# Two edge stages: loop bodies of six groups, shorter waits on a carried row, and an earlier transpose

**Profiler page.** One profiled execution on the slowest core, in us unless ns is written; L12 is line 12 of the kernel. 1 busy time (PEld: TensorE's weight loads), 2 busy tenths in 40 slices (PEclk: granted clock), 3 DMA queues, 4 the chain that ended last, 5 costly groups with the idle time before them and its releaser, 6 DMA issues. The chain is left out here.

```text
span 5446.4 us, 100807 instructions
## 1 busy us (share of the span) xinstructions
PE 4269.5 (78%) x21797; PEld 3195.2 (59%) x21798; DVE 3172.6 (58%) x8542; ACT 1855.7 (34%) x5244; POOL 2129.5 (39%) x2308
## 2 busy tenths in 40 slices
PE   0957777777777897499999667777777776999999
PEld 0534554544444896499744355555555555878777
DVE  2449899899998453001122156666666675555555
ACT  0234444444442232133233334433433431222222
POOL 2245566566653332300122346666656641111111
PEclk9979899899998997799999778778777788999999
DMA  3455555555563213311144423333333321000000
GB/s 96 138 149 165 162 166 166 163 167 167 166 167 106 84 39 130 109 36 37 64 178 178 156 76 90 91 88 92 90 90 88 90 67 45 16 13 15 13 15 11
DMA packets 231661, 541.75 MB, mean 99 GB/s; under 512 B 46655, under 2 KB 129101, under 8 KB 222573
## 3 DMA queue, kind: packets, MB, share of 16 engines
q0 software_dynamic: 112976, 348.83, 23.4%
q1 hardware_dynamic: 118429, 190.49, 10.1%
HBM read 423.60 MB, written 115.55 MB: 99 GB/s over the span
## 5 line engine op out<-in xcount | busy, mean ns | idle before, releaser
L441 POOL DMA_INDIRECT attn_KV<-kv_tab,attn_stage x832 | 836.9, 1006 | 587.3 <-PE attn_SP L556 296.5
L1789 POOL DMA_INDIRECT rel_V<-h_tab,rel_stage x832 | 835.9, 1005 | 586.3 <-PE rel_SP L1889 281.4
L556 PE MATMUL attn_SP<-attn_KV 128*128 128x264 f32 x1664 | 571.0, 438 | 296.5 <-DVE node L658 249.8
L1889 PE MATMUL rel_SP<-rel_V,rel_OH 128*128 128x264 f32 x1664 | 650.0, 515 | 183.0 <-DVE node L1960 145.9
L556 PEld LDWEIGHTS attn_SP<-attn_KV 128*128 128x128 f32 x1664 | 281.2, 201 | 522.6 <-issue 503.0
L1889 PEld LDWEIGHTS rel_SP<-rel_V,rel_OH 128*128 128x128 f32 x1664 | 352.8, 243 | 332.9 <-DVE node L1960 220.0
L543 PE MATMUL attn_QP<-node,attn_OHT 128*128 x1664 | 482.7, 420 | 56.5 <-issue 33.9
L1960 DVE TENSOR_TENSOR node<-node,rel_SP 128x264 f32 x832 | 351.1, 422 | 257.2 <-PE rel_SP L1889 122.8
L2164 ACT ACTIVATE moe_HT<-moe_HB,moe_b 128x128 f32<-128x128 f32 x800 | 228.1, 368 | 670.6 <-PE moe_HB L2181 670.6
L658 DVE SCALAR_TENSOR_TENSOR node<-node,same,attn_SP 128x264 f32 x832 | 395.8, 476 | 60.0 <-DVE attn_carry L701 21.0
L2181 PE MATMUL moe_HB<-moe_YT,moe_W 128*128 128x128 f32 x3200 | 409.9, 283 | 0.0
(11 more groups left out here) (334 smaller groups left out, 6977.9 us busy)
## 6 DMA issues: line engine op xcount, KB each, us to landing
h_tab<-pr_H SPq DMA_DIRECT2D x50, 1056.0 KB
attn_KV<-kv_tab,attn_stage POOLq DMA_INDIRECT x832
rel_V<-h_tab,rel_stage POOLq DMA_INDIRECT x832
kv_tab<-qkv_KV SPq DMA_DIRECT2D x50, 256.0 KB
attn_runs<-runs SPq DMA_DIRECT2D x52, 192.0 KB
rel_runs<-runs SPq DMA_DIRECT2D x52, 192.0 KB
Wd<-in_wd SPq DMA_DIRECT2D x8, 1024.0 KB
y_sorted<-gate_zeros SPq DMA_DIRECT2D x8, 928.0 KB
```

Source lines behind the costliest of these rows:

```text
L441: pool.indirect_dma_start(out=KV[:, i * IT + u, 0:2 * FEAT], out_offset=None, in_=d["kv_tab"][:, :], in_offset=bass.IndirectOffsetOnAxis(a ...
L556: pe.matmul(SP[u % SUMS][:, 0:NUMC], KV[:, j * IT + u, 0:P], KV[:, j * IT + u, FEAT:ROW], start=True, stop=True).then_inc(s["sums"], 1)
L1789: pool.indirect_dma_start(out=V[:, i * IT + u, :], out_offset=None, in_=d["h_tab"][:, :], in_offset=bass.IndirectOffsetOnAxis(ap=stage[:, ...
L1889: pe.matmul(SP[(j + u) % SUMS][:, 0:NUMC], OH[:, j * IT + u, :], V[:, j * IT + u, :], start=True, stop=True).then_inc(s["sums"], 1)
```

**Starting point.**

| | before |
|---|---|
| median of 3 runs | 5456.58 us (5448.0 to 5460.25) |
| profiled execution | 5448.03 us, span 5446.4 us |
| PE busy | 4269.5 us (78%) |
| DVE busy | 3172.6 us (58%) |
| POOL busy | 2129.5 us (39%) |
| ACT busy | 1855.7 us (34%) |
| L701 (carried row), attention | 52 times, 371.4 to 1736.6 us |

**Task.**

```python
# layer 1: attention over the edges
attn = jnp.einsum('ehd,ehd->eh', k[src], q[dst]) + attn_bias
m = jax.ops.segment_max(attn, dst, num_segments=n)
a = jnp.exp(attn - m[dst])
a = a / jax.ops.segment_sum(a, dst, num_segments=n)[dst]
out = jax.ops.segment_sum(v[src] * a[:, :, None], dst, num_segments=n)
...
# layer 3: one weight matrix for each of 8 relations
h_src, h_dst = h_all[edge_type, src], h_all[edge_type, dst]
scores = leaky_relu(h_src . attn_src + h_dst . attn_dst)
amax = jnp.maximum(jax.ops.segment_max(scores, dst, num_segments=n), 0.0)
w = jnp.exp(scores - amax[dst])
w = w / (jax.ops.segment_sum(w, dst, num_segments=n) + 1e-12)[dst]
out = jax.ops.segment_sum(h_src * w[..., None], dst, num_segments=n)
```

**Patch.** The loop helper is replaced by one with six periods in the loop body; three periods are still run ahead of the loop and three behind it. All five engines of both edge stages use it.

```diff
-def thirds(eng, body, periods):
-    assert periods % 3 == 0
+def periods_in_sixes(eng, body, periods):
+    assert periods % 6 == 0
     for k in range(3):
         body(k, k, 0)
-    with eng.Fori(0, periods // 3 - 2) as it:
-        for i in range(3):
-            body(it * 3 + (3 + i), i, it + 1)
+    with eng.Fori(0, periods // 6 - 1) as it:
+        for n in range(6):
+            body(it * 6 + (3 + n), n % 3, it * 2 + (1 + n // 3))
     for k in range(periods - 3, periods):
         body(k, k % 3, k // 3)
```

In the attention stage, TensorE's body turns the scores between the first two pairs of query rows:

```diff
                     dst_rows(k, i, to, 0)
-                    dst_rows(k, i, to, 1)
                     if has(g, G):
                         pe.wait_ge(s["reduced"], (g + 1) * PAIRS)
 
                         need(pe, s["rescaled"], g)
                         pe.transpose(T, ST[:, :], m.ident[:, :]).then_inc(s["st_turned"], 1)
+                    dst_rows(k, i, to, 1)
                     sum_pair(c, n, 0)
```

On VectorE, `LoopLink` makes the engine wait for each operation on the carried row as soon as it is issued. The change puts one wait ahead of the first of them, for the group before, and one ahead of the operation that reads both results. This is the attention stage's `maxima`:

```diff
                         old = carry[0:1, :, 0]
-                        link = LoopLink(dve, s["rows_f"], g, 3)
                         dve.wait_ge(s["row_sums"], 2 * g + 2)
-                        link(dve.scalar_tensor_tensor(fac[0:1, 0, :], back[0:1, 0:HEADS * IT:IT], runs[0:1, j, 0:1], old, ALU.add, ALU.max))
+                        need(dve, s["rows_f"], 3 * g)
+                        dve.scalar_tensor_tensor(fac[0:1, 0, :], back[0:1, 0:HEADS * IT:IT], runs[0:1, j, 0:1], old,
+                                                 ALU.add, ALU.max).then_inc(s["rows_f"], 1)
                         dve.wait_ge(s["most"], 2 * g + 1)
                         dve.scalar_tensor_tensor(B[:, :], runs[:, j, 2 * P:3 * P], col_l, B[:, :], ALU.add, ALU.max).then_inc(s["most"], 1)
-                        link(dve.tensor_scalar(fac[0:1, 1, :], old, FLOOR, None, ALU.max))
+                        dve.tensor_scalar(fac[0:1, 1, :], old, FLOOR, None, ALU.max).then_inc(s["rows_f"], 1)
                         dve.wait_ge(s["most"], 2 * g + 2)
                         dve.scalar_tensor_tensor(B[:, :], B[:, :], FLOOR, TB[:, :], ALU.max, ALU.subtract).then_inc(s["neg"], 1)
+                        dve.wait_ge(s["rows_f"], 3 * g + 2)
                         dve.scalar_tensor_tensor(fac[0:1, 1, :], fac[0:1, 0, :], FLOOR, fac[0:1, 1, :], ALU.max, ALU.subtract).then_inc(s["fac_in"], 1)
-                        link(dve.scalar_tensor_tensor(old, ahead[0:1, IT - 1::IT], lw[0:1, j, HEADS * IT:HEADS * IT + 1],
-                                                      row_l[:, IT - 1::IT], ALU.add, ALU.max))
+                        dve.scalar_tensor_tensor(old, ahead[0:1, IT - 1::IT], lw[0:1, j, HEADS * IT:HEADS * IT + 1],
+                                                 row_l[:, IT - 1::IT], ALU.add, ALU.max).then_inc(s["rows_f"], 1)
```

More of the change, by code:

```diff
@@ L428, in _ @@
                 sp.wait_ge(s["cleared"], 1)
-                thirds(sp, body, PERIODS)
+                periods_in_sixes(sp, body, PERIODS)
             @block.gpsimd
@@ L443, in body @@
                                                     ).then_inc(kv_in[i][u // 4], 16)
-                thirds(pool, body, PERIODS)
+                periods_in_sixes(pool, body, PERIODS)
             @block.scalar
@@ L523, in _ @@
                     to_sbuf(0, q)
-                thirds(act, body, PERIODS)
+                periods_in_sixes(act, body, PERIODS)
             @block.tensor
@@ L608, in _ @@
                     turn_masks(0, q)
-                thirds(pe, body, PERIODS)
+                periods_in_sixes(pe, body, PERIODS)
             @block.vector
@@ L746, in body @@
                             weigh(g, j, 2)
-                thirds(dve, body, PERIODS)
+                periods_in_sixes(dve, body, PERIODS)
                 dve.wait_ge(s["added"], G * IT)
@@ L2012, in maxima @@
                         dve.scalar_tensor_tensor(B[:, :], runs[:, j, P:2 * P], col_f, A[:, :], ALU.add, ALU.max).then_inc(s["most"], 1)
+                        old = carry[0:1, :, 0]
+                        dve.wait_ge(s["row_sums"], 2 * g + 2)
+                        need(dve, s["rows_f"], 3 * g)
+                        dve.scalar_tensor_tensor(fac[0:1, 0, :], back[0:1, 0:HEADS * IT:IT], runs[0:1, j, 0:1], old,
+                                                 ALU.add, ALU.max).then_inc(s["rows_f"], 1)
                         dve.wait_ge(s["most"], 2 * g + 1)
                         dve.scalar_tensor_tensor(B[:, :], runs[:, j, 2 * P:3 * P], col_l, B[:, :], ALU.add, ALU.max).then_inc(s["most"], 1)
+                        dve.tensor_scalar(fac[0:1, 1, :], old, FLOOR, None, ALU.max).then_inc(s["rows_f"], 1)
                         dve.wait_ge(s["most"], 2 * g + 2)
                         dve.scalar_tensor_tensor(B[:, :], B[:, :], FLOOR, T, ALU.max, ALU.subtract).then_inc(s["neg"], 1)
[L2018 to L2022, removed]
+                        dve.wait_ge(s["rows_f"], 3 * g + 2)
                         dve.scalar_tensor_tensor(fac[0:1, 1, :], fac[0:1, 0, :], FLOOR, fac[0:1, 1, :], ALU.max, ALU.subtract).then_inc(s["fac_in"], 1)
-                        link(dve.scalar_tensor_tensor(old, ahead[0:1, IT - 1::IT], lw[0:1, j, HEADS * IT:HEADS * IT + 1],
-                                                      row_l[:, IT - 1::IT], ALU.add, ALU.max))
+                        dve.scalar_tensor_tensor(old, ahead[0:1, IT - 1::IT], lw[0:1, j, HEADS * IT:HEADS * IT + 1],
+                                                 row_l[:, IT - 1::IT], ALU.add, ALU.max).then_inc(s["rows_f"], 1)
                 def factor(g):
```

**Forecast.** Attention was taken as bound by VectorE, the relational stage by handovers between TensorE and VectorE. The terms 21 + 15 + 16 + 10 + 10 - 5 = 67 us off 5456.58 us gave about 5390 us, range 5350 to 5430 us.

**Effect.** Slower: a run takes 0.99% more time than it did.

The change makes the kernel slower: 5514.49 us (median of 10 runs, 5484.94 to 5533.71) against 5457.16 us for the kernel before in the same measurement. The ratio is 1.0099, with a 95% interval of 1.0078 to 1.012. Ratios in this document are taken over the fast runs of both kernels, so they can differ from the quotient of the two medians, which is 1.0105 here.

What follows compares the result with a forecast made beforehand.

Steps and rivals of the forecast that it cites:

- 41 us of gain: Both stages: shorter waits on the carried row and scores turned earlier, 21 + 15 + 10 - 5 us.
- Eight turns fewer save 26 us: Loops of both stages: sixteen turns become eight, saving 8 x 2 = 16 us in attention, 8 x 1.2 = 10 us in relational.
- The rival with the longer body: Both stages: doubled body not at hand, about 1 us issue gaps in 104 periods, near 5490 us; slower had chance 0.07.
- The other engines' turns: Loops of both stages: inside the 16 and 10 us for halved turns; no separate size given per engine.
- The relational stage's turns, 10 us: Relational stage loop: 3.12 us gap at a turn, partly absorbed by other waits; eight fewer save 8 x 1.2 = 10 us.
- The gap behind the carried row, 21 and 15 us: VectorE's add behind the carried row: some 0.4 us less gap per group, 21 us in attention, about 15 us in relational.
- The scores turned earlier, 10 us: Attention: bias add waits 1.18 us for turned scores in one period of three; half counted, 17 x 0.6 = 10 us.
- Small operations among those on B, 5 us lost: Relational stage: moving the small operations costs about 0.2 us a group, mostly in slack, say 5 us.

**Why the prediction was wrong.**

The change was forecast to take 67 us off, and the kernel became 57 us slower. The main cause of the measured outcome is TensorE's loop body in the attention stage. With six periods in it, TensorE stands still for 6.9 to 8.3 us at each of seven turns back, 53.9 us in the profiled execution, before it issues the first matrix product of the next period; VectorE, which bounds the stage, waits with it, 46.8 us at these seven turns. With this one loop put back to three periods and all else changed, the ratio to the kernel before fell from 1.0099 to 1.0027; with this one loop at six periods and nothing else changed, the kernel took 1.0063 of the kernel before (1.0044 to 1.0083; medians 5584.52 against 5536.64 us). So the loop costs 0.6 to 0.9%. It is not the whole loss: the shorter waits and the earlier turn of the scores, counted at 41 us of gain, took 1.0030 of the kernel before with loops of three periods on every engine, 16 us of loss. The three parts, each measured alone, give 0.63, 0.24 and 0.09%, together 0.96 of the 0.99% of the whole change.

Point by point:

- **Eight turns fewer save 26 us.** This is the step that failed most. The prediction read a gap of 2.40 us of VectorE, once in three periods, as the price of a turn, and took that price as fixed while the body doubled. The gap is there at each of the fifteen turns back, 1.8 to 2.9 us, but in eight of them the trace names TensorE's query rows as what VectorE waits for, so it wasn't VectorE's alone to save. And for TensorE the price of a turn is not fixed. Before, the widest gap of TensorE in the attention stage is under 2.5 us, and the instruction queue q8 moves nothing from 600 to 1600 us; after, the gap is 7 to 8 us and q8 moves 53 packets of 16 KB in that stretch, some nine for each lap of about 171 us. The body of three periods stayed at hand lap after lap; that of six is fetched again. The Trainium skill bears on this in "Advanced Engine Details and Errata", section "ISA Cache", where TensorE has 128 KB for instructions, in lines of 16 KB, and the other engines 32 KB. The trace agrees with the line: 0.87 MB in 53 packets is 16.4 KB each. Nine such packets a lap are some 148 KB, more than the 128 KB, and half of it, for three periods, would be less; this is an estimate from the packets and that size, and it fits a body of three periods that is held. The packets of the other instruction queue, q14, are half of that, 8.2 KB (0.73 MB in 89). The Trainium skill's "Runtime: NRT & Kernel Launch", section "Instruction fetch mechanics", has a taken branch to a target that isn't held stall until the page has come, and the gaps of 6.9 to 8.3 us agree. That the fetch is what TensorE waits for is read from three things: gap and traffic come and go together, in three kernels with the long body and in the others without; the other engines' bodies play no part, as the gaps are there with all of them at three periods; and two packets of q8 move in the 9 us ahead of each of the seven rows. No row names it. What part the lower clock has in the cost is open: from 600 to 1600 us it was 0.91 to 0.92 in the three kernels with the long body and 0.93 to 0.96 in all others, 0.94 in the kernel before.
- **The rival with the longer body** was written down, at a chance within 0.07 of slower, as gaps of about a microsecond in each of 104 periods. The kind was right; it falls not on each period but at the turn, at 7 to 8 us, and only in one of the two stages.
- **The other engines' turns.** The change with six periods in every loop but this one took 1.0027 of the kernel before, with three in every loop 1.003. Halving the turns of those loops was worth nothing measurable, where 26 us would be 0.48%. VectorE's waits at its own turns in the attention stage did fall, from 36.7 us at fifteen turns to 19.5 us at seven, but other waits took their place. The prediction turned an idle gap into time, though at eight of the fifteen turns it ended with a wait for TensorE.
- **The relational stage's turns, 10 us.** The stage took 1328.3 us after and 1328.6 us before. TensorE's longer body is fetched there too (q8 moved 22 packets from 3300 to 4300 us and none before), but no gap of this kind is seen in it: behind the first periods TensorE's widest wait for "issue" is 3.7 us there, and 4.7 us in the kernel before.
- **The gap behind the carried row, 21 and 15 us.** The wait did hold back the next add, as predicted, but removing it gained nothing. The next add now starts at once (0.35 us from start to start), but the rows that the first products of a period need come no sooner. Two kernels on one chip show it, one with the shorter waits in the attention stage and one with that stage as before: from 600 to 1600 us, 9.5 us of waits for the carried row are gone, and the first products wait 14.0 us longer. With the shorter waits in both stages the kernel took 1.0024 of the kernel before (1.0008 to 1.004); in the attention stage alone they gave 0.9992 (0.997 to 1.0014), in the relational alone 0.9993 (0.9969 to 1.0016). The prediction took idle time of an engine that is busy 91% for real time. But of the 83.5 us that VectorE waits from 600 to 1600 us in the kernel before, 33.7 us are for TensorE, and TensorE waits far longer for VectorE's adds:

```profile
DVE attn_KV L619 <- PE attn_QP L543: 19.0, 8, 2.7
...
PE attn_SP L556 <- DVE node L658: 181.0, 203, 1.6
```

  The two engines wait for each other, so a wait that is removed can come back at another place.
- **The scores turned earlier, 10 us.** It did remove the wait of the bias add (from 15.0 us in all to 0.0 after the change). But a transpose early in the period makes TensorE wait for what it reads and for the copy of the rescaling factors: idle ahead of it 37.2 us after the change, 1.5 us before. Behind it stand the second query pair and the first sum, for which VectorE then waits: 76.8 us for sums after the change, 36.7 us when only the transpose is put back, 14.1 us before. Alone the move changed nothing (1.0009, 0.9996 to 1.0023).
- **Small operations among those on B, 5 us lost.** Not visible: with this order and the shorter waits in the relational stage alone the kernel was at 0.9993 (0.9969 to 1.0016), too wide to show 5 us, which are 0.1%.

What stays open: the shorter waits in both stages cost 0.24% (0.08 to 0.40%), though for each half alone no cost could be measured, and these waits with the earlier turn cost some 0.3% together. Neither was pinned to one wait.

**What to carry to other kernels.**

Before a loop body is made longer, look at the instruction queues in the stretch of the loop: a queue that moves nothing while the loop runs says that the body is held, and the first thing a longer body may do is to lose that. Here the price sat at the turn, on TensorE, as "issue" ahead of the first instruction of the body. And a gap on the busiest engine is time only if what it needs next is already there: read the wait that would end last once the gap is gone, and check whether a wait moved to the head of an in-order engine now also holds what stands behind it.

**What was not expected of the hardware.**

- The price of a turn jumps with the body's length and differs by engine: for TensorE in the attention stage under 2.5 us with three periods, 6.9 to 8.3 us with six; for VectorE, once TensorE's loop is back at three, 2.2 to 3.4 us with six, where it waits 1.8 to 2.9 us at a turn of the kernel before. In the relational stage the body of six is fetched as well, but less: 22 packets in 1000 us against 53. With TensorE's loop of the attention stage cut back to three periods, the relational loop, itself unchanged at six, had 4 packets from 3300 to 4300 us. Why it is fetched less then is open.
- Engines other than TensorE already had instructions fetched in the loop of three periods (q14, 73 packets from 600 to 1600 us before, 89 after), yet making their bodies longer changed nothing measurable. Which of them q14 serves no run here tells apart.
- The kernel before took 5457 and 5463 us in two of the measurements and 5537 and 5534 us in the other two, some 1.4% apart and more than the whole effect: only ratios to the kernel before on the same chip can be compared.
